# Second attention phase: batches of four key tiles, three score buffers, one output bank, eight probability tiles

### Which function is being tuned?

```python
q = (layernorm(x) @ Wq).reshape(b, n, h, d).transpose(0, 2, 1, 3)   # n = 512
k = (context @ Wk).reshape(b, -1, h, d).transpose(0, 2, 1, 3)       # 8192 keys
v = (context @ Wv).reshape(b, -1, h, d).transpose(0, 2, 1, 3)
sim = jnp.einsum('bhid,bhjd->bhij', q, k) * scale
attn = jax.nn.softmax(sim, axis=-1)
out = jnp.einsum('bhij,bhjd->bhid', attn, v)
return out.transpose(0, 2, 1, 3).reshape(b, n, h * d) @ Wo + bo
```

### Which lines change?

TensorE's batches become four tiles (one key block) long. The score buffers become three (six banks), for which the output keeps one bank in place of two. VectorE copies that bank to `po_raw` at the fourth tile of the next head pair, and the value products of that pair wait for the copy; the normalisation reads `po_raw`. The probability tiles become eight. `wo_raw` shrinks to two slots, loaded in eight pieces.

```diff
@@ -389,7 +389,7 @@
     with ExitStack() as ctx:
         sb = lambda name, shape, dt=F32: ctx.enter_context(nc.sbuf_tensor(name, shape, dt))
         sem = lambda name: t.semaphores.enter_context(nc.semaphore(name))
-        KS, VS, PS = 3, 4, 4
+        KS, VS, PS, SS = 3, 4, 8, 3
         k_raw = sb("k_raw", [P, KS, SB])
         v = sb("v", [P, VS, KT, P])
         k_hi, k_lo = sb("k_hi", [P, 2, SB], F32R), sb("k_lo", [P, 2, SB], F32R)
@@ -400,12 +400,12 @@
         rows = sb("max_rows", [P, N], F32R)
         pick = sb("pick", [P, G, P], F32R)
         ones = sb("ones", [P, DH])
-        l_inv, on = sb("l_inv", [P, N]), sb("on", [P, N])
-        wo_raw = sb("wo_raw", [P, G, D])
+        l_inv, on, po_raw = sb("l_inv", [P, N]), sb("on", [P, N]), sb("po_raw", [P, N])
+        wo_raw = sb("wo_raw", [P, 2, D])
         w_chunk = sb("w_chunk", [P, 2, CHUNK])
         quant = Quantizer(nc, t.semaphores, ctx, "wq", CHUNK)
-        sc = ctx.enter_context(nc.psum_tensor("sc", [P, 2, 2, N], F32))
-        po = ctx.enter_context(nc.psum_tensor("po", [P, 2, N], F32))
+        sc = ctx.enter_context(nc.psum_tensor("sc", [P, SS, 2, N], F32))
+        po = ctx.enter_context(nc.psum_tensor("po", [P, N], F32))
         pl = ctx.enter_context(nc.psum_tensor("pl", [P, N], F32))
         k_in, v_in = ([sem(f"{n}_in{b}") for b in range(s)] for n, s in (("k", KS), ("v", VS)))
         k_hi_done, k_lo_done = sem("k_hi_done"), sem("k_lo_done")
@@ -414,7 +414,8 @@
         sc_full, p_done, pv_done = sem("sc_full"), sem("p_done"), sem("pv_done")
         sum_dve = sem("sum_dve")
         l_full, l_done, on_done, on_hi, on_lo = (sem(n) for n in ("l_full", "l_done", "on_done", "on_hi", "on_lo"))
-        wo_loaded, wo_hi, wo_lo = sem("wo_loaded"), sem("wo_hi"), sem("wo_lo")
+        wo_in = [sem(f"wo_in{b}") for b in range(2)]
+        wo_hi, wo_lo, po_out = sem("wo_hi"), sem("wo_lo"), sem("po_out")
         w_in, w_out = ([sem(f"{n}{b}") for b in range(2)] for n in ("chunk_in", "chunk_stored"))
         PER = NSB * KT
         CHUNKS = len(GATED) * NSB
@@ -447,8 +448,11 @@
                 sp.dma_start(v[:, n % VS].rearrange("p k d -> p (k d)"), t.values[g, j]).then_inc(v_in[n % VS], 16)
                 if n < 2:
                     load_chunk(n)
-                if n == 2:
-                    sp.dma_start(wo_raw[:], dram["L0_xattn_Wo"].rearrange("(g p) n -> p g n", p=P)).then_inc(wo_loaded, 16)
+                if 2 <= n < 2 + G:
+                    w = n - 2
+                    if w >= 2:
+                        sp.wait_ge(wo_lo, w - 1)
+                    sp.dma_start(wo_raw[:, w % 2], dram["L0_xattn_Wo"][w * P:(w + 1) * P, :]).then_inc(wo_in[w % 2], 16)
                 if stored < CHUNKS and steps_before((n - 2) * KT) >= (stored + 1) * Quantizer.STEPS:
                     store_chunk(stored)
                     stored += 1
@@ -465,11 +469,11 @@
         @block.gpsimd
         def _(pool):
             pool.memset(ones[:], 1.0).then_inc(ones_done, 1)
-            pool.wait_ge(wo_loaded, 16)
             for g in range(G):
-                pool.tensor_copy(t.wo[:, 0, g, :], wo_raw[:, g, :]).then_inc(wo_hi, 1)
+                pool.wait_ge(wo_in[g % 2], 16 * (g // 2 + 1))
+                pool.tensor_copy(t.wo[:, 0, g, :], wo_raw[:, g % 2, :]).then_inc(wo_hi, 1)
                 pool.wait_ge(wo_hi, g + 1)
-                pool.tensor_tensor(t.wo[:, 1, g, :], wo_raw[:, g, :], f32(t.wo[:, 0, g, :]), ALU.subtract).then_inc(wo_lo, 1)
+                pool.tensor_tensor(t.wo[:, 1, g, :], wo_raw[:, g % 2, :], f32(t.wo[:, 0, g, :]), ALU.subtract).then_inc(wo_lo, 1)
 
         @block.vector
         def _(dve):
@@ -491,9 +495,16 @@
                 dve.wait_ge(l_full, g + 1)
                 dve.reciprocal(l_inv[:], pl[:]).then_inc(l_done, 1)
                 dve.wait_ge(l_done, g + 1)
+                dve.wait_ge(po_out, g + 1)
                 if g:
                     dve.wait_ge(on_lo, g)
-                dve.tensor_tensor(on[:], po[:, g % 2], l_inv[:], ALU.mult).then_inc(on_done, 1)
+                dve.tensor_tensor(on[:], po_raw[:], l_inv[:], ALU.mult).then_inc(on_done, 1)
+
+            def take_outputs(g):
+                dve.wait_ge(pv_done, (g + 1) * PER)
+                if g:
+                    dve.wait_ge(on_done, g)
+                dve.tensor_copy(po_raw[:], po[:]).then_inc(po_out, 1)
 
             def outputs_lo(g):
                 dve.wait_ge(on_hi, g + 1)
@@ -514,6 +525,8 @@
                     dve.tensor_tensor(s, s, probs[:, i % PS], ALU.add).then_inc(sum_dve, 1)
                 if i % KT == 1 and i // KT + 1 < PAIRS:
                     keys_lo(i // KT + 1)
+                if g and n == KT - 1:
+                    take_outputs(g - 1)
                 if g and n == 8:
                     normalise(g - 1)
                 if g and n == 12:
@@ -526,6 +539,7 @@
                         dve.wait_ge(quant.step, step)
                     quant.instruction(dve, k, w_chunk[:, c % 2])
                     step += 1
+            take_outputs(G - 1)
             normalise(G - 1)
             outputs_lo(G - 1)
@@ -550,7 +564,7 @@
                 if i >= PS:
                     act.wait_ge(pv_done, i - PS + 1)
                     act.wait_ge(sum_dve, i - PS + 1)
-                act.activation(probs[:, i % PS], sc[:, i % 2], ACT.Exp, scale=SCALE).then_inc(p_done, 1)
+                act.activation(probs[:, i % PS], sc[:, i % SS], ACT.Exp, scale=SCALE).then_inc(p_done, 1)
                 if i % KT == 0 and i // KT + 1 < PAIRS:
                     keys_hi(i // KT + 1)
                 if g and n == 10:
@@ -569,16 +583,16 @@
                 g = pair // NSB
                 if kt == 0:
                     pe.wait_ge(k_lo_done, pair + 1)
-                if i >= 2:
-                    pe.wait_ge(p_done, i - 1)
+                if i >= SS:
+                    pe.wait_ge(p_done, i - SS + 1)
                 s = slice(kt * P, (kt + 1) * P)
                 for n, (w, a) in enumerate(((k_hi, 0), (k_lo, 0), (k_hi, 1))):
                     for h in range(2):
                         r = heads_of(h)
-                        pe.matmul(sc[:, i % 2, h, :], w[r, pair % 2, s], t.q[r, a, g, :], start=(n == 0), stop=False)
+                        pe.matmul(sc[:, i % SS, h, :], w[r, pair % 2, s], t.q[r, a, g, :], start=(n == 0), stop=False)
                 for h in range(2):
                     r = heads_of(h)
-                    mm = pe.matmul(sc[:, i % 2, h, :], pick[r, g, :], rows[r, :], start=False, stop=True)
+                    mm = pe.matmul(sc[:, i % SS, h, :], pick[r, g, :], rows[r, :], start=False, stop=True)
                 mm.then_inc(sc_full, 1)
 
             def weigh_values(i):
@@ -587,10 +601,10 @@
                 pe.wait_ge(p_done, i + 1)
                 if kt == 0:
                     pe.wait_ge(v_in[pair % VS], 16 * (pair // VS + 1))
-                if n == 0 and g >= 2:
-                    pe.wait_ge(on_done, g - 1)
+                if n == 0 and g:
+                    pe.wait_ge(po_out, g)
                 for h in range(2):
-                    mm = pe.matmul(po[heads_of(h), g % 2, :], v[:, pair % VS, kt, heads_of(h)], probs[:, i % PS, h, :],
+                    mm = pe.matmul(po[heads_of(h), :], v[:, pair % VS, kt, heads_of(h)], probs[:, i % PS, h, :],
                                    start=(n == 0), stop=(n == PER - 1))
                 mm.then_inc(pv_done, 1)
@@ -608,14 +622,14 @@
 
             pe.wait_ge(rows_done, 1)
             pe.wait_ge(pick_done, G)
-            for b in range(0, TILES + 2, 2):
-                for i in (b, b + 1):
-                    if i < TILES:
+            for b in range(0, TILES + KT, KT):
+                if b < TILES:
+                    for i in range(b, b + KT):
                         scores(i)
-                for i in (b - 2, b - 1):
-                    if i >= 0:
+                if b:
+                    for i in range(b - KT, b):
                         weigh_values(i)
-                if b % PER == 4 and b > PER:
+                if b % PER == KT and b > PER:
                     sum_keys(b // PER - 1)
             sum_keys(G - 1)
         t.wo_lo = wo_lo
```

### What does the profiler show before the change?

One profiled execution on the slowest core, in us unless ns is written; L12 is line 12 of the kernel. 1 busy time (PEld: TensorE's weight loads), 2 busy tenths in 40 slices (PEclk: granted clock), 3 DMA queues, 4 the chain that ended last, 5 costly groups with the idle time before them and its releaser, 6 DMA issues. The chain is left out here.

```text
span 2557.3 us, 33878 instructions
## 1 busy us (share of the span) xinstructions
PE 2422.7 (95%) x13480; PEld 1543.9 (60%) x13480; DVE 1923.2 (75%) x2512; ACT 1038.7 (41%) x1469; POOL 86.7 (3%) x72
## 2 busy tenths in 40 slices
PE   5999999999998999999999999999979999979797
PEld 4666666666665444444444444444457898868686
DVE  3788888888887988888888888888873677672566
ACT  3333333333333555555555555555522333323321
POOL 0100100100000300000000000000010000000000
PEclk9999999999998999999999999999989999989898
DMA  3223323223223222222222222222120000031200
GB/s 127 92 106 110 117 89 118 107 102 109 107 107 138 73 89 74 87 77 86 81 84 83 84 79 87 80 83 84 60 81 1 1 1 1 1 149 41 91 1 17
DMA packets 104413, 198.56 MB, mean 78 GB/s; under 512 B 9792, under 2 KB 22080, under 8 KB 103232
## 3 DMA queue, kind: packets, MB, share of 16 engines
q1 hardware_dynamic: 104256, 196.40, 21.6%
HBM read 119.56 MB, written 76.81 MB: 77 GB/s over the span
## 5 line engine op out<-in xcount | busy, mean ns | idle before, releaser
L514 DVE TENSOR_TENSOR sums<-sums,probs 128x1024 f32<-128x1024 f32 x496 | 609.9, 1230 | 167.1 <-ACT probs L553 159.1
L305 DVE TENSOR_REDUCE maxima<-sc 128x2 f32<-128x1024 f32 x512 | 603.2, 1222 | 160.8 <-PE sc L372 160.8
L553 ACT ACTIVATE probs<-sc 128x1024 f32<-128x1024 f32 x512 | 512.6, 1022 | 460.1 <-PE sc L581 460.0
L593 PE MATMUL po<-probs,v 128*64 128x512 f32 x2048 | 497.7, 607 | 0.0
L578 PE MATMUL sc<-q,k_hi 64*128 64x512 f32 x2048 | 434.0, 420 | 18.0 <-DVE k_lo L488 18.0
L578 PEld LDWEIGHTS sc<-q,k_hi 64*128 64x128 f32 x2048 | 193.6, 186 | 259.0 <-issue 100.6
L346 PE MATMUL work<-ctxT,wk 128*128 128x512 f32 x1152 | 301.0, 406 | 8.2 <-POOL ctxT L295 8.2
L357 PE MATMUL work<-wv,ctxT 128*128 128x512 f32 x1152 | 300.1, 405 | 0.0
L593 PEld LDWEIGHTS po<-probs,v 128*64 128x64 f32 x2048 | 124.8, 136 | 243.9 <-issue 169.6
L346 PEld LDWEIGHTS work<-ctxT,wk 128*128 128x128 f32 x1152 | 207.5, 189 | 94.2 <-issue 46.2
L357 PEld LDWEIGHTS work<-wv,ctxT 128*128 128x128 f32 x1152 | 207.3, 189 | 85.8 <-issue 46.5
(11 more groups left out here) (249 smaller groups left out, 2344.4 us busy)
## 6 DMA issues: line engine op xcount, KB each, us to landing
keys<-k_out SPq DMA_DIRECT2D x128, 256.0 KB, 2.0
values<-v_out SPq DMA_DIRECT2D x32, 1024.0 KB, 4.3
k_raw<-keys SPq DMA_DIRECT2D x128, 256.0 KB, 2.6
v<-values SPq DMA_DIRECT2D x128, 256.0 KB, 2.4
ctx_raw<-in_ctx SPq DMA_DIRECT2D x16, 768.0 KB, 4.7
w_raw<-in_L_attn_w SPq DMA_DIRECT2D x8, 1024.0 KB, 6.1
w_chunk<-in_L_ffn_w_gate SPq DMA_DIRECT2D x16, 176.0 KB, 2.7
quantised_gate<-w_chunk SPq DMA_DIRECT2D x16, 176.0 KB, 1.8
```

What stands on the lines that cost most here:

```text
L305: dve.tensor_reduce(t.maxima[:, j, qt, :, g], sc[:, m % 2], AX.X, ALU.max).then_inc(sc_free, 1)
L514: dve.tensor_tensor(s, s, probs[:, i % PS], ALU.add).then_inc(sum_dve, 1)
L553: act.activation(probs[:, i % PS], sc[:, i % 2], ACT.Exp, scale=SCALE).then_inc(p_done, 1)
L593: mm = pe.matmul(po[heads_of(h), g % 2, :], v[:, pair % VS, kt, heads_of(h)], probs[:, i % PS, h, :], start=(n == 0), stop=(n == PER - 1))
```

### What were the times without the change?

| | before |
|---|---|
| time, median of 3 runs | 2557.83 us (2557.66 to 2558.14) |
| profiled execution, its own time | 2559.08 us |
| span of the profile | 2557.3 us |
| granted TensorE clock, mean share of full speed | 0.978 |
| busy: TensorE matmul / VectorE / ScalarE | 95% / 75% / 41% |
| second phase, first to last score matmul of L581 | 820.8 to 1858.4 us |

### What was predicted before the run?

The prediction took TensorE to bound the second phase, busy 196.4 of 200 us. Turns -43, k_lo wait +3 and output copy +1 summed to about -39 us, giving 2518 us, range 2507 to 2533.

### Faster or slower?

The kernel now needs 1.5% less time.

The changed kernel takes 2517.74 us (median of 4 runs, 2517.38 to 2518.35) against 2557.74 us for the kernel before, run beside it: a ratio of 0.9845, 95% interval 0.9833 to 0.9856, about 40 us less.

The account below looks back on a forecast made before the run.

Parts of the forecast that it names:

- A turn costs 0.34 us, 128 fewer make 43 us: TensorE, second phase: each turn from scores to values and back costs about 0.34 us; 128 of 256 go, 43 us less.
- The even value step: TensorE's value products: an even step estimated at about 0.43 us, leaving some 0.14 us more at the four steps' two ends.
- Three score buffers suffice and are needed: Scores between TensorE and ScalarE: ScalarE needs 4.2 us in a four-tile batch of about 7.5 us, so three buffers suffice.
- VectorE might fall behind and hold every key block: Rival: each of 128 key blocks waits about 0.5 us for k_lo, +64 against -43, about 2579 us; slower by over 0.2%: 0.06.
- The waits for k_lo grow by some 3 us, as the normalisation comes as one lump: TensorE's wait for k_lo, 18.0 us in all, stays and grows by some 3 us: VectorE's normalisation lump meets a shorter batch.
- The copy of the output bank is exposed once at the end, +1 us: VectorE's copy adds under 1 us per head pair, hidden behind four tiles of scores, exposed once at the end: +1 us.
- 43 less 4: Whole sum: -43 us for the turns, +3 for the k_lo wait, +1 for the copy, about -39 us.

### Why the prediction came out right, and where it was right by luck

The prediction was 2518 us; the time is 2517.74. The main cause is shown: TensorE turns between scores and value products half as often, and a turn costs 0.35 us of its time. One, two and four tiles to a batch take 2.14, 3.92 and 7.51 us in the traces. With the changed kernel's buffers and batches of two the kernel took 2550.4 us, with batches of one 2636.1 us. With batches of two and the value products four tiles behind their scores it took 2554.3 us, so the cost is not a wait for a fresh exponential.

- *A turn costs 0.34 us, 128 fewer make 43 us.* Right: 0.33 us from the two batch lengths, 0.35 from the series. The even value step that was estimated at 0.43 us is now seen: the loads for these steps start 0.43 us apart. What happens at a turn is read from the trace, not isolated: between two score steps the weights of the next one are loaded a step ahead; at the turn both loads start only with their matmuls. The weight loads of the changed kernel (PEld) beside the matmuls:

```profile
1397.76 0.19 PEld L595 LDWEIGHTS sc<-max_rows,pick 64*128 64x128 f32 x2
1398.00 0.40 PE L595 MATMUL sc<-max_rows,pick 64*128 64x512 f32 x2
1398.32 0.20 PEld L607 LDWEIGHTS po<-probs,v 128*64 128x64 f32 x4 [0.37 <-ACT probs L567]
1398.33 3.65 PE L607 MATMUL po<-probs,v 128*64 128x512 f32 x16
...
1401.91 0.18 PEld L592 LDWEIGHTS sc<-q,k_hi 64*128 64x128 f32 x2 [0.81 <-issue]
1401.91 0.51 PE L592 MATMUL sc<-q,k_hi 64*128 64x512 f32 x2
```

  The score weights are 64 rows high, the value weights 128. The Trainium skill, "TensorE: Matmul & The Clock Gate", section "The mechanism", says that a load is pulled ahead of running matmuls when it goes to rows that they do not use, or to the background weight buffer. The trace agrees with the second of these within a stretch of one kind: the two matmuls of a score step take 64 rows each and run together (0.40 us for the two, 0.39 for one), and the loads for the next step run beside them though no rows are free. Why the load at a turn does not come ahead in the same way is not shown.
- *Three score buffers suffice and are needed.* Right: with two of them batches of four took 2626.4 us, slower than before the change, and 8.46 us a batch. The loss was 0.95 us a batch.
- *VectorE might fall behind and hold every key block.* It did not: its idle time before the additions fell from 167 to 126 us, and the waits for k_lo stayed at 17.1 us (18.0 before).
- *The waits for k_lo grow by some 3 us, as the normalisation comes as one lump.* Right in the cause: the seven waits behind the normalisation grew by 7 x (2.16 - 1.81) = 2.5 us, and with the normalisation moved two tiles later they fell to 1.17 us each and the kernel to 2503.0 us. Wrong in the total: it fell from 18.0 to 17.1 us, as the long wait near the start of the phase went at the same time.
- *The copy of the output bank is exposed once at the end, +1 us.* Wrong, by little: from the sum of the keys to the output projection it is 7.73 us after and 7.72 before. The copy runs while TensorE sums the keys.
- *What the sum lacked: the output weights in pieces.* The prediction gave this part of the change no term. It alone makes the kernel before 5.7 us faster (2551.4 against 2557.1 us): GpSimd's long run beside VectorE's additions had made TensorE wait 4.11 us and then run at half clock for a stretch, which cost 2.3 us more.
- *What the sum also lacked: the clock.* TensorE falls from 2.4 to 1.2 GHz (a granted clock of 0.50) for a few microseconds behind some of the waits for the normalisation: four times after the change, twice before, at 1.55 us each, so 3.1 us lost. The part behind the phase is 2.2 us longer; 1.0 us of it is the output projection, which takes 24.90 in place of 23.86 us at a granted clock of 0.88 in place of 0.92, and the rest is open. With the normalisation moved two tiles later this part takes 687.5 us, as before the change, so it is no fixed cost of the change.

The terms by the traces: 43.5 for the turns (128 x 0.34) and 5.6 for the start of the phase (3.3 of waits, 2.3 of clock), less 2.5 for the longer waits and 3.1 for the clock, make 43.5, where the phase shows 43.3. Less 2.2 behind it they make 41.3, where the two profiled executions differ by 41.7 us and the medians by 40.0. The forecast had 43 less 4. That its total stood within a microsecond is luck: the step that left out the output weights (about 6 us too little gain) and the step that left out the clock and what follows the phase (about 5 us too little loss) nearly cancel.

### What carries over to other kernels?

Where TensorE is full, look at the starts of its matmuls, not at its busy time: a step that is longer at each change from one kind of product to another is paid for each change, and longer batches take it away. Longer batches need more buffers for the engine that works between the two kinds (three score buffers here); each half of such a change alone can lose or do nothing. A short wait of the full engine can cost more than its own length: here moving the normalisation by two tiles took 6.9 us of waits and 6.2 us of low clock away. When a total comes out right, check the terms: here two that were not seen nearly cancelled.

### What did the runs show of the hardware?

- *VectorE beside GpSimd.* In the kernel before, four additions of two operands in SBUF took 2.3 us each while GpSimd worked on the output weights, against 1.23 us on average; five of GpSimd's eight conversions took 1.6 us there, the first, beside no addition, 0.61 us. In the changed kernel one conversion took 5.53 us. The Trainium skill, "SBUF — State Buffer", section "SBUF: two separate sides", says that the two share one pair of ports, which one of them holds for a whole instruction, also when VectorE reads two SBUF operands and GpSimd reads SBUF. The trace agrees with that: the addition at 838.94 us ends 1.1 us after GpSimd's instruction of 838.90 to 840.17, and the conversion of 840.11 ends 0.5 us after the addition.
- *The clock after short waits.* The seven waits of each kernel for the normalisation differ in length, and so does how often the granted clock fell behind them: 2.16 us, 4 of 7 (changed kernel); 1.81 us, 5 of 28 (the kernel before, with its weights in pieces, and the two kernels with batches of two); 1.1 to 1.2 us, 0 of 21 (batches of one, batches of four with two score buffers, and the later normalisation). These are counts from one execution of each kernel, and the kernels differ in more than the wait. With the normalisation moved, 6.9 us less of waiting brought 6.2 us of clock with it.
- *A pause within the scores costs more than its idle time.* With two score buffers, TensorE's idle time of 0.18 us at 1408.89 set the start back by 0.35 us against an even step, and the first step behind it took 0.33 us in place of 0.23.
